# Tile 2's energies in two halves around the turns of tile 1's rows, its A and v in another form, two moves on ScalarE

**Profiler page.** One profiled execution on the slowest core, in us unless ns is written; L12 is line 12 of the kernel. 1 busy time (PEld: TensorE's weight loads), 2 busy tenths in 40 slices (PEclk: granted clock), 3 DMA queues, 4 the chain that ended last, 5 costly groups with the idle time before them and its releaser, 6 DMA issues.

```text
span 231.6 us, 4016 instructions
## 1 busy us (share of the span) xinstructions
PE 224.0 (97%) x1450; PEld 197.7 (85%) x1452; DVE 167.5 (72%) x302; ACT 114.0 (49%) x327; POOL 112.8 (49%) x131
## 2 busy tenths in 40 slices
PE   7799799999999999999999999999999999999995
PEld 2566599998878989899988899899988899999994
DVE  2969979999979867798578596798667666592612
ACT  3898775966764637377533237455521312132220
POOL 4687979999787716233740406222720402240240
PEclk9999999999999999999999999999999999999999
DMA  6989994211100103210201013110200022201102
GB/s 190 400 281 263 410 399 80 45 23 25 22 12 11 27 0 113 27 23 0 48 0 23 0 25 113 24 23 4 45 3 11 13 45 93 45 14 34 23 0 91
DMA packets 21331, 17.54 MB, mean 76 GB/s; under 512 B 16320, under 2 KB 17344, under 8 KB 21312
## 3 DMA queue, kind: packets, MB, share of 16 engines
q1 hardware_dynamic: 20880, 17.03, 24.7%
q10 hardware_dynamic: 432, 0.26, 0.5%
HBM read 11.29 MB, written 2.33 MB: 59 GB/s over the span
## 4 chain that ended last, share of the span: by engine, by line
PE 90%; DVE 4%; DMA 2%; ACT 1%; POOL 1%; issue 1%; DVEq 0%
PE ffn L347 12%; PE ffn L348 12%; PE ffn L349 12%; PE HT L347 11%; PE HT L349 11%; PE HT L348 11%; PE in L1333 3%; PE att L1280 3%; PE att L347 3%; PE att L349 3%; PE att L348 3%; PE in L1317 2%; DMA rows<-in_x 2%; PE att L1297 2%; PE att L1293 1%; PE att L1292 1%
## 5 line engine op out<-in xcount | busy, mean ns | idle before, releaser
L510 POOL TENSOR_TENSOR hT_lo<-h,hT_hi 128x512 fp32r<-128x512 f32 x28 | 36.4, 1303 | 60.6 <-ACT hT_hi L716 60.5
L347 PE MATMUL HT<-xfT,w1T_hi 128*128 128x256 f32 x208 | 58.9, 283 | 0.0
L348 PE MATMUL HT<-xfT,w1T_hi 128*128 128x256 f32 x208 | 58.7, 282 | 0.0
L349 PE MATMUL HT<-xfT,w1T_lo 128*128 128x256 f32 x208 | 58.6, 282 | 0.0
L347 PE MATMUL ffn<-w_hi,hT_hi 128*128 128x512 f32 (+1 forms) x112 | 43.0, 384 | 0.0
L348 PE MATMUL ffn<-w_lo,hT_hi 128*128 128x512 f32 (+1 forms) x112 | 42.6, 380 | 0.0
L349 PE MATMUL ffn<-w_hi,hT_lo 128*128 128x512 f32 (+1 forms) x112 | 42.6, 380 | 0.0
L348 PEld LDWEIGHTS HT<-xfT,w1T_hi 128*128 128x128 f32 x208 | 39.1, 188 | 0.4
L347 PEld LDWEIGHTS HT<-xfT,w1T_hi 128*128 128x128 f32 x208 | 39.1, 188 | 0.4
L349 PEld LDWEIGHTS HT<-xfT,w1T_lo 128*128 128x128 f32 x208 | 39.3, 189 | 0.0
L1032 DVE TENSOR_TENSOR_SCAN first<-doubling,in 128x512 bf16<-128x512 bf16 (+1 forms) x32 | 34.7, 1085 | 0.8
(11 more groups left out here) (192 smaller groups left out, 423.5 us busy)
## 6 DMA issues: line engine op xcount, KB each, us to landing
w_raw<-in_w1T SPq DMA_DIRECT2D x7, 512.0 KB, 6.1
w_raw<-in_w SPq DMA_DIRECT2D x7, 512.0 KB, 9.6
out<-rows SPq DMA_DIRECT2D x7, 256.0 KB, 2.0
rows<-in_x SPq DMA_DIRECT2D x1, 1024.0 KB, 13.9
c_rep<-c_rows SPq DMA_DIRECT2D x8, 112.0 KB, 3.5
rows<-in_x SPq DMA_DIRECT2D x2, 256.0 KB, 4.0
rows<-in_x SPq DMA_DIRECT2D x1, 512.0 KB, 8.4
firstT<-first SPq DMA_TRANSPOSE x32, 2.4
```

What stands on the lines that cost most here:

```text
L347: nc.tensor.matmul(ps, lhs_hi, rhs_hi, start=start, stop=False)
L348: nc.tensor.matmul(ps, lhs_hi, rhs_lo, start=False, stop=False)
L349: return nc.tensor.matmul(ps, lhs_lo, rhs_hi, start=False, stop=stop)
L510: nc.gpsimd.tensor_tensor(hT_lo[:, m % 2, :], h[:, m % 2, :], hT_hi[:, m % 2, :].bitcast(f32), ALU.subtract).then_inc(hT_lo_ready, 1)
```

**Starting point.**

| what | value |
|---|---|
| time, median of 3 | 233.46 us (233.45 to 234.21) |
| profiled execution, its time | 233.46 us |
| profiled execution, its span | 231.6 us |
| TensorE (PE) busy | 224.0 us, 97% of the span |
| VectorE (DVE) busy | 167.5 us, 72% |
| ScalarE (ACT) busy | 114.0 us, 49% |
| GpSimd (POOL) busy | 112.8 us, 49% |
| chain that ended last | PE 90%, DVE 4%, DMA 2%, ACT 1%, POOL 1%, issue 1% |
| granted clock of TensorE | nine tenths or more in all 40 slices |

**Task.**

```python
def xattn(pcd_up, pcd_down, Wq, Wk, Wv, Wskip):
    q = einsum('oc,bcn->bon', Wq, pcd_up)
    k = einsum('oc,bcm->bom', Wk, pcd_down)
    v = einsum('oc,bcm->bom', Wv, pcd_down)
    attention = softmax(einsum('bcn,bcm->bnm', q, k) / sqrt(C), axis=-1)
    return einsum('oc,bcn->bon', Wskip, pcd_up) + einsum('bnm,bcm->bcn', attention, v)

def ffn(x, c1_w, c2_w, w1, w2t):            # 1792 inner columns in blocks of 32
    xf = x.reshape(B * T, M)
    blk = (xf @ c1_w.T @ c2_w.T).reshape(B * T, n_blocks, 32)
    idx = argmax(blk, axis=-1) + arange(0, 1792, 32)
    h = relu(einsum('bkm,bm->bk', w1[idx], xf))
    return einsum('bk,bkm->bm', h, w2t[idx])

x = x + tanh(g_xattn) * xattn(layernorm(x), ctx, ...)
x = x + tanh(g_ffn) * ffn(layernorm(x), ...)
```

**Patch.** AV(2) on TensorE computes tile 2's A and v each in three passes into one region, as it does for tile 1, in place of a wide product whose second half VectorE adds; VectorE's adds for tile 2 go. The energies of tile 2 are made in two halves, one before and one after the turns of tile 1's rows, and the dummy products before it are eight instead of twelve. On ScalarE the copy of w2's first chunk goes behind the copies of the turned rows, and the copy of w1's chunk 10 goes between these. On VectorE the low parts of the turned rows and the row maxima of tile 2 alternate, and the low part of w1's chunk 8 goes behind them.

```diff
--- before.py
+++ after.py
@@ -791,13 +791,13 @@
             w1_high(7)
             w1_high(8)
             w1_high(9)
+            xfT_high(0)
+            w1_high(10)
+            xfT_high(1)
             w2_high(0)
-            xfT_high(0)
-            xfT_high(1)
             t_high(0)
             exps(2, 0)
             t_high(1)
-            w1_high(10)
             exps(2, 1)
             PT_high(2, 0)
             ctx_high(3)
@@ -945,11 +945,11 @@
             def AV_low(t):
                 dve.wait_ge(AV_hi_ready, t + 1)
                 A_rest(t)
-                if t == 1:
+                if t <= 2:
                     v_rest(t).then_inc(AV_lo_ready, 1)
                     return
                 v_rest(t).then_inc(AV_rest_ready, 1)
-                dve.wait_ge(AV_rest_ready, t - 1)
+                dve.wait_ge(AV_rest_ready, t - 2)
                 for b in range(PAIR):
                     lo = A_block(A_lo(t), b)
                     nc.vector.tensor_tensor(lo, AV_ps(t)[b * C:(b + 1) * C, M:2 * M], lo.bitcast(f32), ALU.add)
@@ -1107,13 +1107,13 @@
             x2_step(1)
             AV_low(2)
             xf_step(1)
+            xfT_low(0)
+            row_max(2, 0)
+            xfT_low(1)
+            row_max(2, 1)
             w1_low(8)
-            xfT_low(0)
-            xfT_low(1)
-            row_max(2, 0)
-            row_max(2, 1)
+            t_low(0)
             w1_low(9)
-            t_low(0)
             t_low(1)
             w1_low(10)
             inv_sums(2, 0)
@@ -1253,7 +1253,7 @@
                 nc.tensor.matmul(v_ps(t), ctx_hi(t), flat(WT[:, 0, :, :]), start=True, stop=False)
                 nc.tensor.matmul(v_ps(t)[:, 0:M], ctx_lo(t), WT_hi[:, 0, :], start=False, stop=True).then_inc(AV_done, 1)
 
-            def energy(t):
+            def energy(t, halves=(0, 1)):
                 if t == 0:
                     pe.wait_ge(A0_lo_ready, 1)
                     pe.wait_ge(up0_lo_ready, 1)
@@ -1263,7 +1263,7 @@
                 if t > 2:
 
                     pe.wait_ge(xfT_lo_ready, t)
-                for j in range(ND):
+                for j in (2 * half + n for half in halves for n in range(2)):
                     js = slice(j * P, (j + 1) * P)
                     cs = slice(j % 2 * PAIR * M, (j % 2 + 1) * PAIR * M)
                     last = three_passes(e_ps(t, j // 2)[:, cs], up_hi(t)[:, js], up_lo(t)[:, js], A_hi(t), A_lo(t))
@@ -1426,11 +1426,13 @@
             xattn(1)
             AV(2)
             turn_xf(0)
-            keep_busy(4)
-            keep_busy(4)
-            keep_busy(4)
+            keep_busy(2)
+            keep_busy(2)
+            keep_busy(2)
+            keep_busy(2)
+            energy(2, (0,))
             turn_xf(1)
-            energy(2)
+            energy(2, (1,))
             low_rank(0)
             low_rank(1)
             HT(0, 0)
```

**Predicted.** TensorE, busy 97% of the span, was taken to bound the kernel; 0.85 us from earlier turns plus 0.3 us from the energies made about 1.15 us, mostly reaching the end: 232.3 us, between 231.7 and 233.3 us.

**Effect.** Run time stayed within half a per cent, down by 0.38%.

| | before | after |
|---|---|---|
| time, median of 20 executions each | 234.08 us (233.10 to 234.91) | 233.27 us (232.83 to 234.03) |
| ratio | 1 | 0.9962, 95% interval 0.9950 to 0.9974 |
| profiled execution: time, span | 233.46, 231.6 us | 234.03, 232.2 us |
| TensorE busy | 224.0 us, 97% | 225.2 us, 97% |
| chain that ended last | PE 90%, DVE 4% | PE 89%, DVE 6% |

The changed kernel is faster by 0.38%, 0.81 us between the medians. It is also steadier: its times spread over 1.2 us, those of the kernel before over 1.8 us, and 11 of these 20 are at 234.0 us or more. Ratios and their intervals leave out executions more than 1.5% above the fastest of the same kernel, which are two of the ten in the last experiment.

A forecast was written before the change was run, and what follows sets the result against it.

The forecast's parts named there:

- the adds on VectorE: Before tile 1's turns: without VectorE's four correction adds for tile 2, normalisation starts earlier and the turns start 0.85 us earlier.
- the slow case: VectorE's normalisation of tile 1: even at its slow 0.95 us it ends near 26.5 us instead of 27.40 us.
- w2's chunk: On ScalarE: the turned rows are no longer held behind w2's chunk, which came at 27.21 us; no gain stated.
- Half of the energies ahead of the turns: TensorE around tile 1's turns: w1's products start about 2.55 us after the turns instead of 2.88, 0.3 us more.
- What reaches the end: After the earlier exponentials: GpSimd's and VectorE's later work should keep up, so most of about 1.15 us reaches the end.
- the three outcomes: Whole kernel's time: faster by over 0.5% 0.48, within 0.5% 0.45, slower by over 0.5% 0.07.
- The counter-case: After fewer dummies the clock falls, 24 w1 products take 0.24 us each; 2.9 us lost, time 235.2 us; no own chance.

The follow-up runs named there:

- the last experiment: The changed kernel with w2's first chunk copied ahead of both turned rows again on ScalarE; 236.58 us against 234.36 us, ratio 1.0038 without the two longest.

**Why the prediction missed.**

**The main cause.** The change is faster because ScalarE no longer waits for w2's first chunk before it copies the turned rows of tiles 0 and 1. That chunk landed at another time in each trace in which it was waited for, between 27.12 and 28.67 us from the start. With the copy ahead, w1's products started about 3.1 us after ScalarE began it (27.21 to 30.33 and 27.12 to 30.20 us in two executions of the kernel before, 27.57 to 30.64 us with the new form of A and v alone), and from there to the end it is 201.3 to 201.4 us in all three. Counted from VectorE's variance of tile 1, copies that began after 2.58, 2.77 and 2.93 us gave first products after 5.70, 5.85 and 6.00 us. In the first of the three TensorE's own list still set the start, as with only the copy moved it is 5.71 us; from there on, a chunk that lands later puts off the end by about as much. Moving only that copy behind the turned rows took the kernel from 234.36 to 233.41 us, ratio 0.9964 (0.9943 to 0.9984), and its times from a spread of 2.5 us to one of 0.6 us. The whole change has 0.9962. Putting the copy back ahead in the changed kernel brought the scatter back: the four of ten executions at full clock took 233.3 to 235.0 us, and the other six, in which the clock fell as well, 236.5 to 237.4 us. That the copy's place makes the scatter is shown by these two runs; that the long executions of the kernel before are those in which the chunk lands late is inferred, as none above 234 us was traced.

**The step that failed: the adds on VectorE.** The prediction said that VectorE's adds for tile 2 hold up the normalisation of tile 1's rows, and that without them the turns start 0.85 us earlier. They gave nothing: with the new form of A and v alone, which takes the adds away, the turns started at 27.46 us, before at 27.45 us, and the changed kernel with the adds put back took 233.21 us, with 233.27 us for the changed kernel. The normalisation starts earlier and only takes longer: 0.95 us with the adds, 1.91 us in the changed kernel, 1.88 us with the new form alone. Its end hangs on GpSimd: in the kernel before, in the changed one and with the new form alone it comes 0.74 us after the recorded end of GpSimd's subtract for w1's chunk 1, which starts right after the reciprocal root that the normalisation needs. When GpSimd was made to wait for it, the normalisation took 0.54 us. The prediction took 0.95 us for the slow case, a duration read while the subtract was already near its end. The Trainium skill describes such a hold under "SBUF — State Buffer", section "SBUF: two separate sides": a VectorE operation in one of its two-port modes and a GpSimd operation share a pair of ports as an exclusive lock, held for the whole instruction by whichever starts first. The traces agree: 1.91 us behind the subtract, 0.54 us ahead of it. No run here shows in which mode the normalisation ran, and why it ended 0.74 us after the subtract instead of its own 0.54 us stays open.

**The step that was left without a price: w2's chunk.** The prediction noted that ScalarE would no longer hold the turned rows behind w2's chunk and put no time to it. In the one trace before, the chunk landed at 27.21 us, early enough that it hardly counted: with only the copy moved, w1's products start 5.71 us after the variance, in that trace 5.70 us. But this was a quick execution, 233.46 us against a median of 234.08 us. The cost of that wait was in the other executions, and only their scatter showed it: moving that copy alone was worth 0.95 us, 234.36 to 233.41 us.

**Half of the energies ahead of the turns: right, a little smaller.** From turns to w1's products 2.64 us instead of 2.88, 0.24 us where 0.33 were expected; the low part of tile 1's rows ends the wait, as foreseen, by 0.24 us. The times fit but do not show it by themselves: the change without the new form of A and v took 233.21 us, w2's copy moved alone 233.41 us, each beside other runs of the kernel before (234.64 and 234.36 us), and the intervals of their ratios overlap (0.9919 to 0.9963 and 0.9943 to 0.9984).

**What reaches the end: right for the gain that came.** GpSimd and VectorE kept up in the changed kernel; from w1's first product to the end it is 201.3 us before and after. With GpSimd made to wait for the normalisation, and w1's products 1.07 us earlier by that, it is 202.0 us: for a gain of the size that the prediction expected they did not keep up there, though that wait had also held back GpSimd's own list.

**The sum.** 0.85 us from the adds and 0.3 us from the energies were expected, 1.15 us in all; measured were 0.81 us, of which the copy's move carries the greater part and the energies, by the traces, about 0.2 us. The forecast of 232.3 us was 1.0 us too low; 0.6 us of that is its starting point, the quick 233.46 us. That 233.27 us lies just within the range is luck: a gain from the copy's move, which the sum put at nothing, came in place of the 0.85 us that did not. Of the three outcomes it gave most, 0.48, to faster by over 0.5%; measured was 0.38%. The counter-case, a fall of the clock after fewer dummies, did not come: in nineteen of twenty executions of the changed kernel the mean clock is 1.0, and the fall in the other lies at 9 to 12 us. It was near: with the copy of w2's chunk ahead and the rest of the change kept, the mean clock was 0.993 or less in six of ten executions, while in the kernel before, which has that copy ahead and twelve dummies, it was 0.999 or 1.0 in forty of forty. What part the dummies have in that was not tried.

**What to carry to other kernels.**

An engine that works through a fixed list should not stand before a late transfer while work that others need already lies behind it: put the copy that waits for the transfer behind that work. One profile shows one landing; if the times of a kernel scatter, look for the wait in the trace that a transfer ends, and price it by the scatter, not by the row. Before work is taken off VectorE, see what GpSimd does in the same stretch, since a shorter list may only start its next operation earlier behind the same hold.

**What the runs showed that was not expected.**

- The first chunk of w2, issued in the same order in every kernel, was waited for until 27.12 to 28.67 us in five traces: 1.5 us of difference in the landing. In the last of them, with the copy ahead in the changed kernel, the DMA engines were at full share from 27 to 33 us (1.02 and 1.03).
- After a pause of TensorE of 1.14 to 1.15 us ahead of the turns, the granted clock stayed at full speed in both traces of the kernel before; after pauses of 0.84 and 1.85 us in the changed kernel with w2's copy ahead, it fell (a mean of 0.64 from 30 to 33 us, w1's products 0.21 us apart instead of 0.12 us). By the mean clock it fell in six of the ten executions of that kernel.
- Taking the hold off the normalisation brought w1's products 1.07 us forward, from 5.49 to 4.42 us after the variance, and 0.6 us of that was lost again ten microseconds later, where TensorE had to have GpSimd's second half of tile 2's probabilities: it came 14.93 us after the variance, no earlier than the 14.96 us of the changed kernel with the old form of A and v. Whether another place for GpSimd's subtract keeps the whole of it was not tried.
